# The first attention of a transformer program: heads in pairs on two 64-row tiles of TensorE

## The diff under test

The 128 rows of a query tile still hold two heads, but each is now multiplied by itself on 64 rows of TensorE, and the two matmuls stand next to each other in the program and write two different banks. The keys lie once for each half, without zero padding, and the query tensors are no longer zeroed. A step is a pair of heads. The six banks form three pairs that score units and shift units use in turn, so a score unit can wait for an exponential and a shift unit for maxima. The mask is added by matmuls of 64 rows, one for each half of the mask's rows and each head; for the unit of tiles 1 and 3 one such matmul serves both tiles. Each exponential covers two banks, that is, two heads. The lag between first and second scoring is three pairs instead of six heads; eight slots of probabilities are kept instead of six. At the start the projection of the second query unit and a quarter of the value projection stand behind the first scores, and ScalarE issues the DMAs that spread the first queries. Six tiles of the output projection, in place of four, stand among the last steps.

```diff
-PSLOTS, PSLOT = 6, 13 * P
+PSLOTS, PSLOT = 8, 13 * P
...
-            self.a_k2 = tensor(f, "a_k2", [P, 2, KV0, SEQ], F32R)
+            self.a_k2 = tensor(f, "a_k2", [P, KV0, SEQ], F32R)
...
-    SBANK = {0: (0, 0), 1: (0, P), 2: (1, 0), 3: (2, 0)}
-    T0BANK, T13BANK, T2BANK = 3, 4, 5
+    PAIRS, LAG = H0 // 2, 3
+    SCORE_TILES, SCORE_BANK, SCORE_COL = ((3,), (2, 0), (1,)), (0, 4, 2), {3: 0, 2: 0, 0: 3 * P, 1: 0}
+    SHIFT_TILES, SHIFT_BANK = ((0,), (1, 3), (2,)), (2, 0, 4)
+    PROBS_AT = {1: 0, 3: 3 * P, 2: 6 * P, 0: 9 * P}
+    MASK_BANK = 3
     O, W = 6, 7
-    FILL_BANK = {("k",): W, ("v",): O, ("q", 0): T2BANK, ("q", 1): T13BANK, ("q", 2): W, ("q", 3): W}
+    FILL_BANK = {("k",): W, ("v",): O, ("q", 0): 5, ("q", 1): W, ("q", 2): W, ("q", 3): W}
     YBANK = (0, 1, 2, W)
     FILLS = [("k",), ("q", 0), ("v",), ("q", 1), ("q", 2), ("q", 3)]
     TAKES = [("k",), ("q", 0), ("q", 1), ("q", 2), ("q", 3)]
-    BEHIND = 6
-    LAST_STEP = H0 + BEHIND - 1
+    STEPS = PAIRS + LAG
     COPIES = 6
-    FILL_STEPS = {5: (("q", 2), (0, 1)), 6: (("q", 2), (2, 3)), 13: (("q", 3), (0, 1)), 14: (("q", 3), (2, 3))}
-    TAKE_STEPS = {2: ("q", 1), 7: ("q", 2), 15: ("q", 3)}
-    SPLIT_STEPS = {0: ("q", 2), 4: ("q", 3), 9: ("o", 0), 11: ("o", 1), 17: ("o", 2), 19: ("o", 3)}
-    QUERY_STEPS, KEY_STEPS = {10: 2, 17: 3}, {5: 2, 13: 3}
-    WEIGHT_STEPS = {22: 0, 23: 1, 26: 2, 27: 3}
+    VALUE_STEP, VALUE_PARTS = 5, ((0, 3), (1, 2))
+    FILL_STEPS = {0: (("q", 1), (0, 1)), 1: (("q", 1), (2, 3)), 2: (("q", 2), (0, 1)), 3: (("q", 2), (2, 3)),
+                  6: (("q", 3), (0, 1)), 7: (("q", 3), (2, 3))}
+    TAKE_STEPS = {1: ("q", 1), 3: ("q", 2), 7: ("q", 3)}
+    SPLIT_STEPS = {0: ("q", 2), 2: ("q", 3), 5: ("o", 0), 6: ("o", 1), 9: ("o", 2), 10: ("o", 3)}
+    QUERY_STEPS, KEY_STEPS = {5: 2, 9: 3}, {3: 2, 7: 3}
+    WEIGHT_STEPS = {11: 0, 12: 1, 13: 2, 14: 3}
     WEIGHT_PARTS = len(WEIGHT_STEPS)
-    NEXT_WEIGHTS = 30
-    AHEAD_RESULTS = {33: ((0, 0), (0, 1)), 34: ((0, 2), (0, 3))}
+    LOAD_STEPS = {6: 8, 8: 9}
+    NEXT_WEIGHTS = 16
+    COPY_STEP, INVERT_STEP, SCALE_STEP = 7, 8, 9
+    AHEAD_RESULTS = {16: ((0, 0), (0, 1)), 17: ((0, 3), (1, 0)), 18: ((1, 1), (1, 3))}
...
+    def max_count(self, s, unit):
+        if s == 0:
+            return (5, 7, 8)[unit]
+        return 2 * TB * s + (2, 6, 8)[unit]
     @staticmethod
-    def scored_head(n):
-        return {1: 2, 2: 1, 9: 10, 10: 9}.get(n, n)
-    def spread_total(self, u):
-        return 16 * self.COPIES * max(1 + u, 2 * u)
-    def scores(self, pe, n):
-        pr, nc = self.pr, self.nc
-        u, j = divmod(self.scored_head(n), UH)
-        if n == 0:
-            pe.wait_ge(self.spread[0], 16 * self.COPIES)
-        if n == UH:
-            pe.wait_ge(self.spread[0], self.spread_total(u))
-        if n == 2 or n == UH + 2 or n % UH == 0 and u > 1:
-            pe.wait_ge(self.spread[1], self.spread_total(u))
-        rows = slice(0, P // 2 if n in (0, 1, UH, UH + 1) else P)
-        q2 = pr.a_q2[u][rows, j // 2, :]
-        k2 = pr.a_k2[rows, j % 2, UKV * u + j // self.GROUP, :]
-        for q in QORDER:
-            bank, col = self.SBANK[q]
-            if q != 1 and n:
-                pe.wait_ge(self.max, TB * (n - 1) + {3: 1, 2: 2, 0: 4}[q])
-            nc.tensor.matmul(pr.ps[:, bank, col:col + P * (q + 1)], q2[:, P * q:P * q + P], k2[:, 0:P * (q + 1)],
-                             start=True, stop=True).then_inc(self.score, 1)
+    def exp_count(m, unit):
+        return 3 * m + unit + 1
+    def drained(self, m, unit):
+        return 3 * (m + self.LAG - self.PAIRS) + unit
+    def shift_bank(self, m, unit):
+        k = self.drained(m, unit)
+        return self.SHIFT_BANK[unit] if k < 0 else (2, 4)[k % 2]
+    def wait_score_bank(self, pe, s, unit):
+        user, m = ((1, s - 1 - self.LAG), (2, s - 1 - self.LAG), (0, s - self.LAG))[unit]
+        if m >= 0:
+            pe.wait_ge(self.exp, self.exp_count(m, user))
+        elif s:
+            pe.wait_ge(self.max, self.max_count(s - 1, unit))
+    def score_tile(self, pe, s, e, q):
+        pr = self.pr
+        u, i = divmod(s, UH // 2)
+        if i == 0 and q == TB - 1:
+            if u < 2:
+                pe.wait_ge(self.spread[e], self.spread_total(u))
+            else:
+                pe.wait_ge(self.spread[1], self.spread_total(u))
+        unit = [q in tiles for tiles in self.SCORE_TILES].index(True)
+        at, rows = self.SCORE_COL[q], slice(P // 2 * e, P // 2 * e + 3 * HD0)
+        self.nc.tensor.matmul(pr.ps[:, self.SCORE_BANK[unit] + e, at:at + P * (q + 1)],
+                              pr.a_q2[u][rows, i, P * q:P * q + P], pr.a_k2[rows, s // 2, 0:P * (q + 1)],
+                              start=True, stop=True).then_inc(self.score, 1)
+    def scores(self, pe, s, unit):
+        self.wait_score_bank(pe, s, unit)
+        for q in self.SCORE_TILES[unit]:
+            for e in range(2):
+                self.score_tile(pe, s, e, q)
+    def first_scores(self, pe):
+        pe.wait_ge(self.taken, 3)
+        for e in range(2):
+            for q in QORDER:
+                self.score_tile(pe, 0, e, q)
...
+    def wait_shift_bank(self, pe, m, unit):
+        s, k = m + self.LAG, self.drained(m, unit)
+        if k < 0:
+            pe.wait_ge(self.max, self.max_count(*((s - 1, 2), (s, 0), (s, 1))[unit]))
+        elif k == 0:
+            pe.wait_ge(self.max, self.max_count(self.PAIRS - 1, 2))
+        elif k == 1:
+            pe.wait_ge(self.exp, self.exp_count(m - 1, 2))
+        else:
+            pe.wait_ge(self.exp, self.exp_count(m, unit) - 2)
+    def shifted_scores(self, pe, m, unit):
         pr, nc = self.pr, self.nc
-        u, j = divmod(m, UH)
-        g = m // self.GROUP
-        if m % self.GROUP == 0:
-            pe.wait_ge(self.m_in, 32 * (g + 1))
-        if m == 0:
-            pe.wait_ge(self.taken, 4)
-        q2, k2 = pr.a_q2[u][:, j // 2, :], pr.a_k2[:, j % 2, UKV * u + j // self.GROUP, :]
-        for n, (tiles, bank) in enumerate((((0,), self.T0BANK), ((1, 3), self.T13BANK), ((2,), self.T2BANK))):
-            after(pe, self.exp, 3 * (m - 1) + n + 1 if m else 0)
-            for k in tiles:
-                at = 3 * P if k == 3 else 0
-                nc.tensor.matmul(pr.ps[:, bank, at:at + P * (TB - k)], k2[:, P * k:P * k + P],
-                                 q2[:, P * k:SEQ], start=True, stop=False)
-                last = nc.tensor.matmul(pr.ps[:, bank, at:at + P], pr.identb[:], self.turned_mask(),
-                                        start=False, stop=True)
-            last.then_inc(self.shifted, 1)
-    PROBS_AT = {1: 0, 3: 3 * P, 2: 6 * P, 0: 9 * P}
-    def values(self, pe, g):
+        u, i = divmod(m, UH // 2)
+        if unit == 0 and m % 2 == 0:
+            pe.wait_ge(self.m_in, 32 * (m // 2 + 1))
+        self.wait_shift_bank(pe, m, unit)
+        tiles, bank = self.SHIFT_TILES[unit], self.shift_bank(m, unit)
+        choose, masks = self.mask_tables()
+        for n, k in enumerate(tiles):
+            at = 3 * P * n
+            for e in range(2):
+                rows = slice(P // 2 * e, P // 2 * e + 3 * HD0 + 2)
+                nc.tensor.matmul(pr.ps[:, bank + e, at:at + P * (TB - k)], pr.a_k2[rows, m // 2, P * k:P * k + P],
+                                 pr.a_q2[u][rows, i, P * k:SEQ], start=(n == 0), stop=False)
+        for half in range(2):
+            for e in range(2):
+                rows = slice(P // 2 * e, P // 2 * e + P // 2)
+                out, mask = pr.ps[:, bank + e, 0:P], masks[rows, P * half:P * half + P]
+                if len(tiles) == 2:
+                    out = pr.ps[:, bank + e, :].rearrange("p (a n) -> p a n", n=P)[:, 0:TB:3, :]
+                    mask = mask.unsqueeze(1).broadcast_to([P // 2, 2, P])
+                last = nc.tensor.matmul(out, choose[rows, P // 2 * (1 - half):P // 2 * (1 - half) + P], mask,
+                                        start=False, stop=(half == 1))
+                if half == 1:
+                    last.then_inc(self.shifted, 1)
+    def values(self, pe, g, part):
         pr, nc = self.pr, self.nc
-        pe.wait_ge(self.exp, 3 * self.GROUP * (g + 1))
-        if g == 0:
-            pe.wait_ge(self.fetched, self.FILLS.index(("v",)) + 1)
-        after(pe, self.copied, g)
-        for k in range(TB):
+        if part == 0:
+            pe.wait_ge(self.exp, self.exp_count(2 * g + 1, 2))
+            if g == 0:
+                pe.wait_ge(self.fetched, self.FILLS.index(("v",)) + 1)
+            after(pe, self.copied, g)
+        for k in self.VALUE_PARTS[part]:
             at, wide = self.PROBS_AT[k], P * (TB - k)
             for i in range(self.GROUP):
                 slot = (self.GROUP * g + i) % PSLOTS
                 last = nc.tensor.matmul(pr.ps[32 * i:32 * i + 32, self.O, P * k:SEQ], pr.a_v[:, k, g, :],
-                                        pr.a_p[:, slot, at:at + wide], start=(k == 0), stop=(k == TB - 1))
-        last.then_inc(self.out, 1)
```

(229 more changed lines are left out.)

61 lines of the change are left out of this document (20 added, 41 removed).

## The computation

```python
b, s, _ = x.shape                       # per batch entry: s = 512, D = 512
q = (x @ wq).reshape(b, s, 32, 16)      # 32 heads of size 16
k = (x @ wk).reshape(b, s, 8, 16)       # 8 key/value heads, 4 query heads each
v = (x @ wv).reshape(b, s, 8, 16)
k = jnp.repeat(k, 4, axis=2)
v = jnp.repeat(v, 4, axis=2)
scores = jnp.einsum('bihd,bjhd->bhij', q, k) * 16 ** -0.5
scores = jnp.where(tril, scores, finfo.min)
attn = jax.nn.softmax(scores, axis=-1)
out = jnp.einsum('bhij,bjhd->bihd', attn, v)
return out.reshape(b, s, 512) @ wo
```

## Baseline

| | us |
|---|---|
| median of 3 runs | 655.46 |
| span of the profiled execution, core 7, the slowest | 655.1 |
| spans of the 8 cores | 645.8 to 655.1 |
| PE busy | 593.3 (91%) |
| DVE busy | 396.7 (61%) |
| ACT busy | 281.9 (43%) |
| POOL busy | 337.8 (52%) |

### Its profile

The page is one execution under the profiler, slowest core; times in us unless marked ns, Lnnn a source line. Parts: engine busy times, 40 slices in busy tenths (PEclk is TensorE's granted clock), DMA queues, the critical chain, the costliest instruction groups (busy, mean ns, idle before and its releaser), DMA issues.

```text
span 655.1 us, 9529 instructions; the slowest of 8 cores (645.8 to 655.1 us)
## 1 busy us (share of the span) xinstructions
PE 593.3 (91%) x3453; PEld 484.1 (74%) x3453; DVE 396.7 (61%) x914; ACT 281.9 (43%) x601; POOL 337.8 (52%) x256
## 2 busy tenths in 40 slices
PE   6699999889997996899999789799998998999986
PEld 6588887867765664788887668689887877889765
DVE  4145103566674805433332777989897989898854
ACT  4433334224463661533332335546443554455440
POOL 3399654110133251397663643767675758575411
PEclk9999999877897998999999989899998999999999
DMA  8532300085362223622200541222332332322000
GB/s 257 156 97 96 98 0 2 22 132 112 57 101 56 58 41 75 225 97 97 80 17 1 197 142 48 81 83 65 97 88 86 85 98 80 97 83 65 0 1 33
DMA packets 29870, 54.12 MB, mean 83 GB/s; under 512 B 9408, under 2 KB 10432, under 8 KB 29696
## 3 DMA queue, kind: packets, MB, share of 16 engines
q1 hardware_dynamic: 29824, 53.51, 30.1%
HBM read 44.65 MB, written 0.52 MB: 69 GB/s over the span
## 4 chain that ended last, share of the span: by engine, by line
PE 60%; DVE 19%; DMA 6%; ACT 6%; issue 5%; SPq 3%; POOL 0%; DVEq 0%; ACTq 0%; POOLq 0%
PE ps L586 17%; PE ps L601 10%; PE ps L1767 5%; PE ps L1685 3%; DVE r_p L1842 3%; ACT r_p L1937 3%; PE ps L1102 3%; DMA hb<-in_deq_b 3%; PE ps L1698 3%; PE ps L1792 3%; PE ps L1729 2%; PE ps L1121 2%; PE ps L1076 2%; PE ps L883 2%; DVE ps L1186 2%
## 5 line engine op out<-in xcount | busy, mean ns | idle before, releaser
L711 DVE SCALAR_TENSOR_TENSOR f_h<-ps,f_bias,f_silu 128x512 f32<-128x512 f32 (+1 forms) x24 | 16.8, 705 | 123.4 <-ACT f_silu L686 123.4
L586 PE MATMUL ps<-xh,f_hi 128*128 128x512 f32 (+1 forms) x192 | 72.5, 377 | 4.6 <-DVE xl L402 4.6
L586 PE MATMUL ps<-xh,f_lo 128*128 128x512 f32 (+1 forms) x192 | 72.3, 377 | 0.0
L586 PE MATMUL ps<-xl,f_hi 128*128 128x512 f32 (+1 forms) x192 | 72.2, 376 | 0.0
L1186 DVE CUSTOM_DVE_ANT_0 ps<-ps,a_causal 128x512 f32<-128x512 f32 (+3 forms) x128 | 58.8, 522 | 21.5 <-PE ps L1076 21.4
L735 POOL TENSOR_TENSOR f_lo<-f_raw,f_hi 128x1024 fp32r<-128x1024 f32 x22 | 53.7, 2439 | 28.9 <-ACT f_hi L650 28.3
L1664 POOL TENSOR_TENSOR r_al<-r_raw,r_ah 128x512 fp32r<-128x512 f32 x40 | 53.6, 1358 | 15.2 <-ACT r_ah L1655 11.8
L2027 POOL TENSOR_TENSOR r_t<-r_t,r_sw 128x512 f32<-128x512 f32 x22 | 28.5, 1298 | 62.2 <-DVE r_sw L1877 62.2
L1280 ACT ACTIVATE a_p<-ps 128x512 f32<-128x512 f32 (+1 forms) x96 | 44.2, 527 | 32.0 <-PE ps L1104 31.7
L1842 DVE TENSOR_SCALAR r_p<-r_p,r_inv 128x512 f32<-128x512 f32 x64 | 56.0, 916 | 1.1
L762 POOL TENSOR_TENSOR f_hl<-f_h,f_hh 128x512 fp32r<-128x512 f32 (+1 forms) x24 | 30.1, 1258 | 50.4 <-ACT f_hh L691 50.2
(11 more groups left out here) (188 smaller groups left out, 1761.2 us busy)
## 6 DMA issues: line engine op xcount, KB each, us to landing
r_raw<-in_at_w SPq DMA_DIRECT2D x80, 256.0 KB, 2.8
f_raw<-in_ffn_w SPq DMA_DIRECT2D x18, 769.0 KB, 4.6
a_raw<-in_at_w SPq DMA_DIRECT2D x10, 256.0 KB, 5.7
a_q<-a_qh SPq DMA_DIRECT2D x16, 128.0 KB, 4.3
x<-in_x SPq DMA_DIRECT2D x4, 256.0 KB, 5.2
a_k<-a_kh SPq DMA_DIRECT2D x16, 64.0 KB, 2.6
a_q<-a_ql SPq DMA_DIRECT2D x8, 128.0 KB, 5.1
a_oc<-a_o SPq DMA_DIRECT2D x8, 128.0 KB, 2.6
```

The lines of the kernel that those rows point to most:

```text
L586: last = self.nc.tensor.matmul(pr.ps[:, bank, tok], w[buf][:, cols], x[:, c, tok], start=(c == 0 and a == 0), stop=(c == C - 1 and a == 2))
```

## A guess before measuring

TensorE was taken to bound the first attention's 97 us, with VectorE next: 66 + 8 (last pairs) + 8 (maxima's round trips) = 82 us, 15 less, so 655.5 - 15 = 640.5, predicted as 641 us, range 631 to 652.

## Timing with the edit

The kernel now needs 2.8% more time.

The changed kernel is slower: 675.61 us (median of 4 runs, 669.89 to 707.8) against 655.03 us for the kernel before on the same chip. The ratio is 1.028, with a 95% interval of 1.023 to 1.034. Medians here are over all executions; the ratios, and the times of the median core given further down, leave out those in which one die ran at a lower clock (such as the one of 707.8 us), so they are what to compare. The profiled execution took 672.3 us by its slowest core, core 5, and its trace holds all eight cores.

What follows compares the result with a forecast made beforehand.

Steps and rivals of the forecast that it cites:

- The two halves overlap and TensorE is relieved: First attention: a pair's halves run side by side, scores (38.1 us) and shifted scores (41.5 us) about halve, some 40 us less.
- TensorE sets the pace: First attention: TensorE is busy for 89.1 of 97.0 us; relieved it needs about 50, leaving VectorE next at 66 us.
- No cost at the start: Start of the first attention: the prediction named no term for work moved behind the first scores.
- The sum: First attention: 66 us of VectorE, 8 for the last pairs and 8 for maxima give 82 us, 15 less than 97.
- 8 us for the round trip of the maxima: Each group's maxima, with a 2.0 us DMA, must return within one pair of about 4 us; 1 us for each of eight groups.
- 8 us for the last pairs and an unchanged tail: Last three pairs, without maxima: about 8 us of shift, exponential and value work outside VectorE's time; the tail behind stays.
- The rival's road: Halves do not overlap, matmuls wait for banks, maxima stall TensorE some 2 us per group net: about 664 us; slower, chance 0.08.

## Afterwards

### Why the prediction was wrong

The forecast was 641 us, 15 us less, within 631 to 652; the change made the kernel 2.8% slower, 675.6 us against 655.0. The row tiles relieve TensorE as forecast. The main cause of the loss is two things that came with them. Work that had filled TensorE's wait ahead of the first scores was moved behind them. And TensorE, with less to do, stood idle for 38 us of the attention instead of 16 and was granted half clock for 52 us of it instead of 22 (medians over the cores). With the old order at the start put back alone the kernel took 663.3 us, with filler matmuls in the waits alone 663.9 us, each a ratio of 1.012 or 1.013 instead of 1.028; with both it was 1.006, and with an earlier copy at the end as well 1.003. Part of these gains is that no single core came in as late: of the median core's loss of about 14 us, the old start takes back 5, the fillers 5, and both together 11. What makes up the last 3 us stays open.

- **The two halves overlap and TensorE is relieved: right.** Scores, shifted scores and masks occupied 74.4 us instead of 109.9, though the core's mean clock was 0.66 instead of 0.86. In the trace most pairs of matmuls start 0 to 7 ns apart. By the Trainium skill, "TensorE: Matmul & The Clock Gate", section "Packing small matmuls — row/col tiling", matmuls in different row groups run at the same time; this trace agrees, with 128 matmuls of 490 ns in 29.1 us. The mask matmuls were forecast to stay at 30.3 us and took 19.2: they overlap too.
- **"TensorE sets the pace", so that relieving it takes 97 us towards VectorE's 66: right at full clock, wrong for the whole stage.** At full clock the kernel before alternated between pairs of 3.9 us, in which TensorE was busy for 3.75 us and VectorE for 3.3, and pairs of 6.6 us, where a group's values came on top, with 6.4 and 5.1. The changed kernel took 4.3 and 4.6 us, with VectorE busy for 3.9 and 4.0: VectorE is next, as forecast. That is about 0.8 us less per pair, and 2.6 us over pairs 6 to 9, among which a projection lies. But the 97 us also held some 17 us at half clock and a step of over 12 us at pair 11, in which TensorE waited 3.3 to 4.3 us, and the average counted these as TensorE's pace.
- **No cost at the start: the step that failed first.** The sum took nothing for the projection and the quarter of the values that were moved behind the first scores. The first shifted score came 21.4 us after the first score instead of 14.3 (16.0 with the old order), because the second query projection held the bank in which the first maxima are turned, and because a pair needs the copies of both heads: the second head's scores waited 3.4 us more. The first six pairs took 41.4 us instead of 30.3; with the old order 35.4. The wait for the second head's copies was still 3.4 us then; that it is what is left of the loss was argued from the trace, and no run took it away.
- **The clock was left out of the sum.** A relieved TensorE was taken to be harmless. It waited 3.0 to 4.2 us before each head of the first pair, 4.2 to 4.7 us at pair 11 and 7.3 us or more ahead of the last output projections (4.0 to 4.2 us before the change), and it stood at 1.2 GHz behind each of these waits. At pair 11 this is not new: the kernel before waited 3.3 to 4.3 us there and its clock fell too, but its pair 12 ran at 2.4 GHz on all cores. In the changed kernel pair 12 took 4.6 us at 2.4 GHz, and on three cores 7.3 us at 1.2 GHz. The slowest core had 85 us at half clock and took 150.7 us from first score to next block, the fastest 47 us and 143.1. The Trainium skill, "TensorE: Matmul & The Clock Gate", section "The HAM clock gate", says that the array's clock is 1.2 GHz by default after idleness and that activity releases 2.4 GHz. By that rule less work can cost time, and the trace agrees: adding 176 useless matmuls made the kernel about 11 us faster, the median core about 5, and the stretch from pair 10 to pair 15 fell to 27.0 us, below the 31.0 of the kernel before. Not all time at half clock is lost: 10 us less of it up to pair 6 gave 0.6 us.
- **8 us for the round trip of the maxima, 1 us for each group: too much.** TensorE's waits for their DMA add up to 5.0 us, and they were 3.5 us before the change. The one long stall is no new one. Pair 11 took 10.3 to 11.4 us, and 12.1 to 13.1 before the change. Issuing the maxima first left it at 11.0 to 12.0 us, since the query copies then came too late.
- **8 us for the last pairs and an unchanged tail: too little.** From the last pair's first score to the last values it was 28.0 us instead of 22.9, and on to the next block 24.4 instead of 21.0. The values waited 1.9 us for a copy behind the next block's weights, and 1.95 us more for the copy of the second to last group, which came just before the last values, not 6 us ahead. With both copies made earlier the two stretches took 24.8 and 26.7 us, and the attention as a whole 0.5 us less. Why the end is longer stays open in the main; its time at half clock rose from 3 to 17 us.
- **The rival's road was another one.** It gave 664 us for halves that do not overlap. They do; the time rose for the order of work and the clock.

### What to carry to other kernels

Before relieving an engine, look at single steps at full clock, not at the stage's average: here the next engine was busy for 8.4 of every 10.5 us, and part of the stage was waits that the relief could not touch. Work that stands in a wait costs nothing; moved out of it, it costs its own time and leaves TensorE idle, which can cost the clock for the work behind it as well. When TensorE has less to do, count its idle stretches anew, and try fillers in the longest ones: they are a cheap test of how much of a slowdown is the clock. Where the time of a program is that of its slowest core, read the median core beside it: another order of the queue, an earlier copy at the end and narrower exponentials seemed to gain 0.6 of a point each, and gave the median core nothing.

### What the runs showed that was not expected

- Matmuls that produce nothing, 176 of them, gave back more than half of the slowest core's loss, the ratio to the kernel before falling from 1.028 to 1.013, and about a third of the median core's.
- With the old start, fillers and the earlier copy at the end, the changed kernel still did not beat the kernel before (1.003, 0.997 to 1.008): what it gains in the middle, 1.6 and 4.7 us, the paired start gives back with 4.3 us and the end with 5.7.
- The queue of the sync engine passes a wait on. Putting one transfer ahead of another moved the 11 us step of pair 11 from one awaited tile to the next and did not shorten it.
